# Expert routing in the norm's program, its lists merged without a second search, the shared output in its own table, gate logits with the gate's weights stationary

**Profile.** One profiled execution on the slowest core, in us unless ns is written; L12 is line 12 of the kernel. 1 busy time (PEld: TensorE's weight loads), 2 busy tenths in 40 slices (PEclk: granted clock), 3 DMA queues, 4 the chain that ended last, 5 costly groups with the idle time before them and its releaser, 6 DMA issues. The chain is left out here.

```text
span 4350.7 us, 74908 instructions
## 1 busy us (share of the span) xinstructions
PE 3807.4 (88%) x26190; PEld 3254.7 (75%) x26190; DVE 2631.4 (60%) x5892; ACT 1499.3 (34%) x4491; POOL 1038.9 (24%) x1686
## 2 busy tenths in 40 slices
PE   6999999997578999999799999897767499997675
PEld 5888888886455999997599999776545389996454
DVE  6777777775877555555755555583553355555633
ACT  3444444443544222223522222253112244442122
POOL 1111111110011333332133333302047400000175
PEclk9999999998788999999899999898889799998898
DMA  2000000000010101011111110100459500002397
GB/s 62 10 10 10 10 10 10 9 4 25 34 39 22 35 34 34 34 34 44 34 35 34 34 34 34 46 1 10 140 143 252 133 1 1 1 1 94 116 249 180
DMA packets 148587, 221.87 MB, mean 51 GB/s; under 512 B 26025, under 2 KB 102505, under 8 KB 147578
## 3 DMA queue, kind: packets, MB, share of 16 engines
q1 hardware_dynamic: 123194, 174.72, 12.7%
q0 software_dynamic: 25152, 44.06, 5.2%
HBM read 182.22 MB, written 36.50 MB: 50 GB/s over the span
## 5 line engine op out<-in xcount | busy, mean ns | idle before, releaser
L1595 PE MATMUL ssm_pBC<-ssm_x_inner_high,ssm_w_bc_high 128*128 128x256 f32 x2304 | 683.6, 297 | 12.9 <-DVE ssm_w_bc_low L1758 12.9
L1595 PE MATMUL ssm_pBC<-ssm_x_inner_low,ssm_w_bc_high 128*128 128x256 f32 x2304 | 640.3, 278 | 0.0
L1595 PE MATMUL ssm_pBC<-ssm_x_inner_high,ssm_w_bc_low 128*128 128x256 f32 x2304 | 639.1, 277 | 0.0
L1595 PEld LDWEIGHTS ssm_pBC<-ssm_x_inner_high,ssm_w_bc_high 128*128 128x128 f32 x2304 | 435.2, 189 | 21.0 <-issue 9.7
L1595 PEld LDWEIGHTS ssm_pBC<-ssm_x_inner_low,ssm_w_bc_high 128*128 128x128 f32 x2304 | 436.3, 189 | 2.4
L1595 PEld LDWEIGHTS ssm_pBC<-ssm_x_inner_high,ssm_w_bc_low 128*128 128x128 f32 x2304 | 434.9, 189 | 0.0
L874 POOL TENSOR_TENSOR attn_a_oss_eps<-attn_a_oss,attn_a_eps_o 128x4 f32<-128x4 f32 x64 | 13.5, 211 | 873.1 <-ACT attn_a_on L779 873.1
L2398 POOL DMA_INDIRECT x_rows<-moe_exp_out,moe_token_of_slot x128 | 203.2, 1587 | 74.0 <-issue 37.2
L2389 POOL DMA_INDIRECT moe_exp_xe<-xn_rows,moe_token_of_slot x128 | 133.7, 1045 | 267.8 <-issue 146.6
L2426 PE MATMUL moe_exp_H<-moe_w,moe_exp_xeT 128*128 128x352 f32 x512 | 179.0, 473 | 1.1 <-issue 1.1
L1725 ACT ACTIVATE ssm_q<-ssm_q 128x4 f32<-128x4 f32 x96 | 19.8, 206 | 437.2 <-POOL ssm_q L1568 437.2
(11 more groups left out here) (520 smaller groups left out, 11860.5 us busy)
## 6 DMA issues: line engine op xcount, KB each, us to landing
moe_w<-in_w13T SPq DMA_DIRECT2D x128, 352.0 KB, 4.2
ssm_w_bc<-in_xw_bc SPq DMA_DIRECT2D x52, 640.0 KB, 5.1
moe_w<-in_w2T SPq DMA_DIRECT2D x128, 192.0 KB, 5.1
attn_a_w_stage<-in_w_qkvg SPq DMA_DIRECT2D x56, 128.0 KB, 2.1
ssm_w_bc<-in_xw_bc SPq DMA_DIRECT2D x26, 256.0 KB, 5.5
xn_rows<-moe_first_xn SPq DMA_DIRECT2D x2, 2560.0 KB
x_rows<-moe_route_zero_rows SPq DMA_DIRECT2D x2, 2176.0 KB, 9.9
x_rows<-all_x SPq DMA_DIRECT2D x2, 2048.0 KB, 8.5
```

The source lines that it names most:

```text
L1595: last = mm(pBC[q][:, h, :], ws[w_part][:, k, h, :], xm[x_part][:, k, ds((m % HB) * SEQ, SEQ)], start=(k + h + w_part + x_part == 0), stop ...
```

**Old kernel.**

- time, median of 3: 4355.83 us
- the profiled execution: time, span: 4352.4 us, 4350.7 us
- busy share of the span: TensorE, VectorE, ScalarE, GpSimd: 88%, 60%, 34%, 24%
- mean granted TensorE clock: 0.943 of full speed
- `x_rows<-all_x`, two transfers of 2048 KB: 8.5 us from issue to landing (median)
- `moe_w<-in_w13T`, 128 transfers of 352 KB: 4.2 us from issue to landing (median)

**Reference program.**

```python
N_EXPERTS, TOPK, CAPACITY, MOE_INTER, SHARED_INTER = 64, 6, 128, 176, 352
x = x + ffn(layernorm(x))
# ffn:
logits = xf @ gate_w.T                                # 2048 x 64
scores = jax.nn.softmax(logits, axis=-1)
gate_vals, idx = jax.lax.top_k(scores, TOPK)
# each expert takes its first 128 tokens in order of position; free slots point at a zero row
buf = buf.at[fe, pos].set(ft, mode='drop')
xe = xpad[buf]
h = silu(xe @ w1[e].T) * (xe @ w3[e].T)
ye = h @ w2[e].T
routed = sum over a token's experts of ye * gate_val
z = (silu(xf @ sw1.T) * (xf @ sw3.T)) @ sw2.T         # the shared expert
return routed + z
```

**Change tried.** The routing's steps become functions that the norm's program calls on each engine behind (TensorE and ScalarE: between) its own. The gate's weights are the stationary operand, four tiles of tokens move past at a time, and the result (experts on partitions) is copied and turned back. The searches leave out the first `8n` columns. The halves' lists are merged by one maximum of the one with the other reversed. ScalarE keeps the shared expert's output and it is stored in four parts as the second table's first content; `x` is stored in the first table by the routing.

```diff
+                for t in range(TILES if then is None else TILES + behind + 2):
+                    if t < TILES:
...
+                    if then and t >= behind:
+                        pe.wait_ge(stored, min(t - behind + 1, TILES) * KD)
+                        then.logits(pe, t - behind)
+                if then:
+                    then.tensor(pe)
@@ moe_layer
-            norm_block(nc, g, layer, keep=xn[:, :, 0:D])
-            route_block(nc, g, a, f"{layer}_route", xn, xn_rows, x_rows, idx, weights)
+            route = route_parts(nc, g, a, f, xn, xn_rows, x_rows, idx, weights)
+            norm_block(nc, g, layer, keep=xn[:, :, 0:D], then=route)
@@ logits
-                            last = mm(R[r][:, u * NE:(u + 1) * NE], g.xT[:, k, t * P:(t + 1) * P], gwT[:, k, :],
-                                      start=(k == 0), stop=(k == KD - 1))
+    def logits(pe, t):
+        if t % 4 == 3 and t < TILES:
+            q = t // 4
+            wait(pe, loaded, 0 if q else 16)
+            wait(pe, turned_kept, q - 1)
+            for k in range(KD):
+                last = nc.tensor.matmul(shared.gate[q % 2][0:NE, :], gwT[:, k, :], g.xT[:, k, q * 512:(q + 1) * 512],
+                                        start=(k == 0), stop=(k == KD - 1))
+            last.then_inc(turned_out, 1)
+        if t >= 5 and t % 4 == 1:
+            q = t // 4 - 1
+            r, u = divmod(q * 4, U)
+            pe.wait_ge(turned_kept, q + 1)
+            for i in range(4):
+                last = nc.tensor.transpose(R[r][:, (u + i) * NE:(u + i + 1) * NE], logitsT[q % 2][:, i * P:(i + 1) * P], g.ident[0:NE, 0:NE])
+            last.then_inc(logits_out, 1)
+    def keep_logits(act, t):
+        if t % 4 == 3:
+            q = t // 4
+            act.wait_ge(turned_out, q + 1)
+            wait(act, logits_out, q - 1)
+            nc.scalar.activation(logitsT[q % 2][:], shared.gate[q % 2][0:NE, :], ACT.Copy).then_inc(turned_kept, 1)
@@ beside, descend, merge (VectorE)
-                    if asked[0] % 16 and done[0] < beside_steps:
-                        shared_step(done[0])
-                        done[0] += 1
+            while done[0] * 27 < hidden_steps * asked[0] and done[0] < hidden_steps:
+                shared.hidden(dve, *divmod(done[0], shared.chunks))
+                done[0] += 1
-                        largest = V.max(top8, values[n % 2][:, 0:width])
+                largest = V.max(top8, values[n % 2][:, n * 8:width])
-                st.mark(V.tensor_copy(both[0][:, 0:CAP], found[0:NE, :]))
-                dve.wait_ge(moved, 1)
-                st.done(V.tensor_copy(both[0][:, CAP:2 * CAP], R[0][0:NE, 0:CAP]))
-                descend(both, 2 * CAP, merged, merged_ready)
+        dve.wait_ge(moved, 1)
+        V.tensor_tensor(merged[:], found[0:NE, :], R[0][0:NE, 0:CAP][:, ::-1], ALU.max).then_inc(merged_ready, 1)
@@ shared output
-    def add(dve, c, u):
-        nc.vector.scalar_tensor_tensor(out=g.x[:, n, :], in0=y[n % 2][:], scalar=0.5, in1=g.x[:, n, :],
-                                       op0=ALU.mult, op1=ALU.add).then_inc(y_added, 1)
+    def keep(act, c, u):
+        n = c * UT + u
+        act.wait_ge(y_ready, n + 1)
+        wait(act, y_stored[c % 2], 16 * (c // 2))
+        nc.scalar.activation(kept[c % 2][:, u, :], y[n % 2][:], ACT.Copy, scale=0.5).then_inc(y_kept, 1)
+    def store(sp, c, rows):
+        sp.wait_ge(y_kept, (c + 1) * UT)
+        sp.dma_start(rows[c * NT:(c + 1) * NT, :].rearrange("(t p) d -> p t d", p=P), kept[c % 2][:]).then_inc(y_stored[c % 2], 16)
@@ sync: routing, and the experts' program
+        sp.dma_start(x_rows[0][0:TOKENS, :].rearrange("(t p) d -> p t d", p=P), g.x[:]).then_inc(pads, 16)
...
+        for c in range(shared.rounds):
+            shared.store(sp, c, x_rows[1])
+        shared.all_stored(sp)
...
-                sp.dma_start(x_rows[0][0:TOKENS, :].rearrange("(t p) d -> p t d", p=P), g.x[:]).then_inc(x_moved, 16)
-                pool.wait_ge(x_moved, 16)
```

More of the change, by code:

```diff
@@ L116, with __init__ @@
 class SharedParts:
-    def __init__(self, sync, gate_up, project, tanh, hidden, add, y_added, rounds, tiles, chunks):
+    def __init__(self, sync, gate_up, project, tanh, hidden, keep, store, all_stored, turns, gate, rounds, tiles, chunks):
         self.sync, self.gate_up, self.project, self.tanh = sync, gate_up, project, tanh
-        self.hidden, self.add, self.y_added = hidden, add, y_added
-        self.rounds, self.tiles, self.chunks = rounds, tiles, chunks
+        self.hidden, self.keep, self.store, self.all_stored = hidden, keep, store, all_stored
+        self.turns, self.gate, self.rounds, self.tiles, self.chunks = turns, gate, rounds, tiles, chunks
+class RouteParts:
+    def __init__(self, turns, sync, gpsimd, logits, keep_logits, tensor, scalar, vector):
+        self.turns, self.sync, self.gpsimd, self.logits, self.keep_logits = turns, sync, gpsimd, logits, keep_logits
+        self.tensor, self.scalar, self.vector = tensor, scalar, vector
 class Shared:
@@ L169, with norm_block @@
 NT = TILES // 2
-def norm_block(nc, g, layer, second=None, scale=None, bias=None, residual=False, keep=None, load=None, make=None):
+def norm_block(nc, g, layer, second=None, scale=None, bias=None, residual=False, keep=None, load=None, make=None, then=None):
     halves = range(2)
-    ring = 4
+    ring, behind = 4, 3
     POOL_TILES = 6
@@ L180, in norm_block @@
         xr = None if keep is not None else [s.sb(f"xr{i}", [P, D]) for i in range(ring)]
-        ps = [s.ps(f"ps{i}", [P, KD, P]) for i in range(ring)]
+        ps = [s.ps(f"ps{i}", [P, KD, P]) for i in range(ring)] if then is None else then.turns
         stats_ready, dve_steps = s.sem("stats_ready"), s.sem("dve_steps")
@@ L197, in _ @@
                     load(sp)
+                if then:
+                    then.sync(sp)
             @block.vector
@@ L244, in _ @@
                     dve.wait_ge(added_late, TILES - POOL_TILES)
+                if then:
+                    then.vector(dve)
             @block.gpsimd
@@ L277, in _ @@
                     pool.wait_ge(added, POOL_TILES)
+                if then:
+                    then.gpsimd(pool)
             @block.tensor
             def _(pe):
[L281 to L286, removed]
+                for t in range(TILES if then is None else TILES + behind + 2):
+                    if t < TILES:
+                        pe.wait_ge(xr_ready, t + 1)
+                        wait(pe, stored, (t - ring + 1) * KD)
+                        for k in range(KD):
+                            last = nc.tensor.transpose(ps[t % ring][:, k, :], normed(t)[:, k * P:(k + 1) * P], g.ident[:])
+                        last.then_inc(turned, 1)
+                    if then and t >= behind:
+                        pe.wait_ge(stored, min(t - behind + 1, TILES) * KD)
+                        then.logits(pe, t - behind)
+                if then:
+                    then.tensor(pe)
             @block.scalar
@@ L293, in _ @@
                         nc.scalar.activation(g.xT[:, :, t * P:(t + 1) * P], ps[t % ring][:], ACT.Copy).then_inc(stored, KD)
+                        if then and t >= behind:
+                            then.keep_logits(act, t - behind)
                         continue
@@ L299, in _ @@
                 act.wait_ge(stored, TILES * KD)
+                if then:
+                    then.scalar(act)
 def wait(engine, sem, value):
@@ L2077, in load, with route_parts @@
         self.nc.sync.dma_start(self.w2[i][:].rearrange("p k n -> p (k n)"), self.a["w2T"][e]).then_inc(self.loaded[i], 16)
[L2080 removed]
+def route_parts(nc, g, a, s, xn, xn_rows, x_rows, idx, weights):
     U = TILES // 2
     two = range(2)
[L2085 to L2146, removed]
[L2147 to L2271 removed]
@@ L2277, in shared_expert @@
-def shared_expert(nc, g, a, layer, s):
+    gwT = s.sb("gate_w", [P, KD, NE])
+    zrow = s.sb("zero_rows", [P, D + NE])
+    order = s.sb("order", [P, U * P])
+    slot = s.sb("slot", [P, 1])
+    nm, sm, rs = (s.sb(n, [P, TILES]) for n in ("nmax", "sum", "rsum"))
+    e, sc, left = (s.sb(n, [P, U, 2, NE]) for n in ("e", "scores", "left"))
+    mask = s.sb("mask", [P, U, 2, NE])
+    top = s.sb("top", [P, TILES, 8])
+    val = [s.sb(f"val{i}", [P, U * P]) for i in two]
+    found = s.sb("found", [P, CAP])
@@ new lines, in route_parts @@
+    merged = s.sb("merged", [NE, CAP])
+    logitsT = [s.sb(f"logitsT{i}", [NE, 512]) for i in two]
+    turned_out, turned_kept = s.sem("logits_turned_out"), s.sem("logits_turned_kept")
+    filler = s.sb("filler", [P, NE])
+    R = [s.ps(f"R{r}", [P, 512]) for r in two]
+    (loaded, pads, made, scores_ready, stored, logits_out, max_ready, exp_ready, mask_ready, mask_turned, val_ready,
+     found_ready, moved, merged_ready, merged_turned, idx_ready) = (s.sem(n) for n in (
+         "loaded", "pads", "made", "scores_ready", "stored", "logits_out", "max_ready", "exp_ready", "mask_ready",
```

(161 more changed lines are left out.)

75 lines of the change are left out of this document (removed).

**Outcome.** The edit saved 1.1% of the run time.

The changed kernel took 4305.63 us (median of 4 runs, 4302.23 to 4311.13) against 4353.65 us for the kernel before (4345.81 to 4361.61): a ratio of 0.9891, 95% interval 0.987 to 0.9912, 48 us less. The profiled execution took 4302.23 us with a span of 4300.5 us; busy shares are 88% TensorE, 60% VectorE, 35% ScalarE and 24% GpSimd, so the averages hardly moved. The stretches of the two mixture layers show what happened.

A forecast was written before the change was run, and what follows sets the result against it. One chain across engines was taken to set the time from logits to the experts' first gather. Terms -15 - 4 - 7 + 2 - 1 = -25 us a layer, -50 us for two, gave 4306 us, 8 in 10 between 4289 and 4324.

The forecast's parts named there:

- The merge: Between last search and first gather: one maximum replaces the 16 short searches TensorE waits for, -15 us a layer.
- The searches: Long searches beside the shared expert: its chain over engines stays, the end and rounds shrink, -4 us a layer.
- the tail behind the last hidden step: Search steps left on VectorE after the shared expert's last hidden step: 9.9 us now, 6.9 us after.
- The gain from shorter rounds: Shared expert's rounds beside the searches: half a microsecond less from a round.
- The front: Logits up to the mask, moved between the norm's transposes: mask expected 7 us earlier a layer.
- the one on queueing: Logits inside the norm: copies and back-turns queue between the transposes, counted within the 7 us expected for the mask.
- Given back: End of routing and first gathers: 2 us lost to a late store, 1 us regained at the gathers, a layer.
- the last store of the shared output: End of routing: last quarter lands in some 4 us, ending the program about 2 us after the list.
- The gathers' gain: Experts' first gathers: without the 2 MB store of x beside them, 1 us may return a layer.
- The way to the other side: Shared output's stores queue behind weight loads, stalling projections and searches some 25 us a layer: 4358 us; slower given 0.02.

**Why the prediction was right in its total and not in all of its terms.**

The forecast was 4306 us, and 4305.63 us was measured. The sum was 25 us a layer, and the traces show 22.6 and 25.4 us, but two of its terms were off in opposite directions. The layers are given in order below, and the times of marks count from the first statistics of the layer's norm.

- The merge, forecast at 15 us a layer: right, 14.9 us in each. This is the main cause of the outcome, 29.8 of the 48 us. With the merge by 16 short searches put back alone, the changed kernel took 4332.49 us (0.9954 of the kernel before instead of 0.9891), TensorE again waited 15.34 us for the merged list where it waits 0.44 us in the changed kernel, and 28.4 of the 29.8 us were still there at the first expert's output. Between the last search and the first gather VectorE and TensorE only take turns, so nearly all that is cut there is time.
- The searches, forecast at 4 us: nearly right, 3.0 and 3.5 us. The step was that they go at the pace of the shared expert's products, tanh and hidden step on three engines, and that only the tail behind the last hidden step belongs to VectorE. The stretch to that step changed by 0.1 and 0.5 us though 16 adds of 0.41 us had left VectorE, and the tail went from 9.9 to 6.95 us (6.9 us were forecast). The gain from shorter rounds, which made up the rest of the 4 us, came to no more than these 0.1 and 0.5 us. With the adds back on VectorE the stretch stayed at 61.1 and 61.4 us, and the tail was 9.1 us.
- The front, forecast at 7 us: too large. The mask came 2.9 and 4.9 us earlier, and 0.9 us of that was lost again at once, since TensorE turned the mask at half the clock, in 1.97 us instead of 1.09 us, after 4.61 us of idleness. The step that failed is the one on queueing: it named the copies and back-turns that queue between the norm's transposes, but not the exponentials, which ScalarE begins only when it has copied the last quarter of the logits. VectorE waited 7.83 us for them. With the first half's exponentials moved ahead of that copy alone, the kernel took 4297.31 us (0.9869), and the product with the order came 4.5 and 3.6 us earlier than in the changed kernel. That is 6.5 and 7.7 us earlier than in the kernel before, so the 7 us of the forecast were there to be had, but not with this order on ScalarE.
- The gate's turned products were part of that term too. With the old form of the products (the tokens stationary), but inside the norm's program, the kernel took 4300.32 us (0.9884, not distinguishable from 0.9891). So what the front gained needs only the overlap with the norm. The old form ran at half the clock in the first layer (0.50, mask at 36.3 us) and at the full clock in the second (1.00, mask at 30.6 us); with the turned form the mask came at 36.6 and 36.3 us.
- Given back, forecast at 2 us for the last store of the shared output and 1 us gained at the gathers, a net loss of 1 us: wrong in sign, and both terms were off. The store was expected to take some 4 us and to end 2 us behind the list. It was issued at 4050.00 us, took 2.8 us and so landed as the list ended, at 4052.86 us. The first gather is issued 0.5 and 0.6 us later than before relative to the list, but a kernel without that store, with the adds back on VectorE, shows nearly the same delay (2.32 us after the list against 2.41 us), so the store costs at most 0.1 us. The gathers' gain was put too low: without the 2 MB store of x beside them their median landing fell from 5.7 to 3.0 us, and the first expert's turn came 3.9 us sooner after the list. Of that 2.7 and 2.9 us were left at the first output: TensorE then waited again for the second gather (0.75 and 0.69 us) and had a granted clock of 0.67, against 0.73 and 0.72 in the kernel before. With the store of x put back alone (one run) the first turn again came 9.9 us after the list.

The front brought 5.0 and 2.9 us less than forecast (2.0 and 4.1 us up to the product with the order, instead of 7 us), and the start of the experts 3.7 and 3.9 us more (2.7 and 2.9 us instead of -1 us). That the total fell within 1 us of the forecast is luck in part: these two errors nearly cancel, and the 50 us were taken from 4355.83 us, while the kernel before has a median of 4353.65 us in the comparison, so that 48 us of gain ended at the same figure.

The way to the other side, ScalarE held by stores queued behind the weight loads, did not happen. In the second layer the weight loads had all been issued by 4003.3 us, before the first part was complete at 4010.4 us. That part took 7.2 us to land and the next three a median of 2.8 us, and ScalarE's idle time ahead of its 16 copies always ended with a product of TensorE.

**What to carry to other kernels.**

A serial step between two stages that are busy is worth nearly its whole length: look for the engine that waits longest there and ask for another algorithm, not for a faster instruction. Where several engines pace a stretch together, work that is moved off one of them is worth only what that engine adds behind the last handover. Find that point in the timeline and cost the tail behind it; here that came out to 0.1 us. When stages of two programs are merged, follow the order of each engine's program, step by step, through the seam: one copy ahead of eight exponentials cost 8.1 us over the two layers. A bulk store that the small transfers do not wait for can still delay those issued beside it: gathers landed after 5.7 us beside one and after 3.0 us without it.

**What the runs showed of the hardware that was not expected.**

- TensorE can be busy without a gap at half the clock for a long time. In the first mixture layer with the tokens stationary it was 10.00 us of 10.00 busy at a granted 0.50 (1.2 GHz), and in the second, with the same instructions, 5.00 of 5.00 at 1.00 (2.4 GHz), in two runs out of two in the same order. The Trainium skill, page "TensorE: Matmul & The Clock Gate", section "What's actually happening", says that the throttled state is the default and that activity releases it. These rows do not contradict it, but here a busy share of 100% in the profile went with either level.
- The eight transposes of the mask took 1.97 us at a granted 0.50 after 4.61 us of idleness, in both layers, and 1.09 us at 1.00 after 1.82 us of it. That cost 0.9 us even in a stretch that VectorE rules. The length of the gap alone does not decide it: in two executions of one kernel the same transposes took 1.09 us after 4.24 us of idleness and 1.97 us after 4.25 us, and the first expert's output came 3.8 us later in the second of them.
- A search of eight maxima took 1.22 us over 1024 columns and 1.10 us over 904, and its replace 1.21 and 1.09 us over 1024 and 912: each column taken away saved about 1 ns.
